# Moving elementwise work from VectorE to GpSimd in a two-block transformer layer: group norm, retention helpers and a 7/9 split of the head sum

## The chip, the cores and the metric

The kernel runs on the 8 cores of one Trainium2 chip. Each core works on one of the 8 sequences of the batch (4096 tokens of 1024 features); nothing is exchanged between cores. The metric is the device time of the slowest core in microseconds (us).

## The reference

One adaLN layer: a modulation vector made from `L0_c` scales and shifts the layer-normed input of two blocks, and gates what each adds to x.

```python
h = _layernorm(x) * (1 + ca) + sa
x = x + ga * attn_block(h)          # retention block
h = _layernorm(x) * (1 + cb) + sb
x = x + gb * ffn_block(h)           # attention over heads, then 8 experts

# retention block
xn = _ln(x, norm1_w, norm1_b)
q, k, v = heads(xn @ wq + bq), heads(xn @ wk + bk), heads(xn @ wv + bv)   # 16 heads of 64
ret = einsum('bhnm,bhmd->bhnd', (q @ k.T) * hd**-0.5 * Dmat, v)           # Dmat: causal decay
gn = ((ret - mu) / sqrt(var + EPS)) * gn_w + gn_b                         # over each head
x = x + (silu(xn @ wg + bg) * gn) @ wo + bo
x = x + (silu(u) * g) @ w_out + b_out      # u, g = split(_ln(x) @ w_in + b_in)

# attention over the 16 heads of one token
h = _rmsnorm(x, gamma1)
q = h @ Wq + bq
k, v = split(((h @ Wdown + bdown) @ Wup + bup))
att = softmax(einsum('bthd,btgd->bthg', q, k) / 8)
x = x + einsum('bthg,btgd->bthd', att, v) @ Wo + bo
x = x + einsum('btd,edf,bte->btf', h2, We, gate)
```

## The kernel before, in words

The program is a setup and four stages, one after the other with a barrier between: p1 (retention with its gate and output projection), p2 (the gated feed-forward), p3 (attention over heads), p4 (the experts). The order on every engine is the order in which the code issues instructions; `op` adds the waits. It keeps, for each buffer key, the last writer and the readers, and waits for them by semaphores; with `self_sems` each instruction of VectorE, ScalarE and GpSimd also waits for the one before it on its own engine. A key often stands for a whole buffer: both token halves of `wointm` have the key "wointm", and `gn16` has the key "gn16".

p1 works on 16 tiles of 256 tokens, each in two halves b of 128. Its loop for tile t issues: `head1(t+1)` (load, transpose, statistics of the next tile), `tailD(t-1)` (the retention of the previous tile: 8 calls of `retp`, two halves of four), then `tail1(t)` (projections q, k, v, g). Between its evictions `tail1` advances a generator by four steps at a time (`adv(4)`). The generator `gB` is the group norm of the previous tile for both halves (`gn1(0)`, then `gn1(1)`) followed by `headB_gen(t+1)`, the row statistics of the next tile. After that come `tailE(t-1)` (transposes of `wointm`, output projection) and `headB2(t+1)`. After the loop stand one bare `tailD`, one bare pair `gn1(0)`, `gn1(1)` and one `tailE`.

`retp` handles two feature chunks: scores (L992), their decay into `spt` on VectorE (L1001), q times its decay into `qt_bf` (L1007), scores times v (L1013), its eviction `intr` on ScalarE (L1021), the product of `qt_bf` and the running state `Gb` (L1025), the sum into `rettm` (L1035), k times v (L1043), the update of the state `G` in float32 (L1051) and its bf16 copy `Gb` (L1057).

`gn1` takes the sums over each head of `rettm` (L1065), squares them on ScalarE into `wointm` (L1069), sums again (L1072), makes mean and inverse deviation in `gn16` (to L1092), and then has five 128x1024 instructions (L1095, L1101, L1107, L1110, L1113). `headB_gen` begins with L761, L765, L769 and L772 on VectorE and Ln and Exp on ScalarE (L775, L778); its next Ln is L835. In `tail1` the q and k projections are L936 and their evictions on ScalarE L944, in two PSUM banks.

p3 works on 16 tiles of 256 tokens as well. `att_b(t, b)` does one half: 16 products of q with one head's k (L1710, alternately on VectorE and GpSimd) and 16 reductions on VectorE (L1715); softmax; then the weighted sum over the 16 heads g: a first product (L1742) and, for each further head, a product (L1750) and a sum (L1757). Heads 0 to 10 are summed by VectorE in `av3`, heads 11 to 15 by GpSimd in `av3g`; VectorE joins the two (L1759). The loop issues `head3(t)`, `proj3(t,0)`, `att_b(t-1,1)`, `proj3(t,1)`, `tail3(t-1)`, `att_b(t,0)`. So on VectorE a call with b = 0 is followed by `head3` of the next tile (which begins with L1563, L1565, L1567, L1569) and one with b = 1 by `tail3` (L1791), while GpSimd's next instructions are the first products of the next call.

Of the kernel before, what the change touches and what calls it, by code (L numbers as in the profile page):

```python
# [204 lines left out]
def build(nc, phases=4):  # L205
# [454 lines left out]
    def p1(c):  # L660
# [22 lines left out]
        def pbuf(t):  # L683
            if t % 2 == 0:
# [7 lines left out]
        A_ = lambda emit, rd=(), wr=(), ww=(): op("scalar", emit, waits=list(ww),  # L692
                                                 incs=[(sa, 1)], reads=rd, writes=wr)

        def mmg(mms, rd=(), wr=(), extra=()):
# [292 lines left out]
        def retp(b, jp):  # L988
# [10 lines left out]
            for hh in range(2):  # L999
# [6 lines left out]
                    rd=("st0e" if hh == 0 else "st1e",), wr=("spt",))  # L1006
            V(lambda e, b=b, j0=j0: e.tensor_tensor(  # L1007
                out=qt_bf[:].rearrange("p (c t) -> p c t", t=128),
# [41 lines left out]
            for dj in range(2):  # L1050
# [5 lines left out]
                    op0=ALU.mult, op1=ALU.add), rd=("ssum", "G"), wr=("G",))  # L1056
            V(lambda e, j0=j0: e.tensor_copy(  # L1057
                out=P["Gb"][:, 64 * j0:64 * (j0 + 2)],
# [3 lines left out]
        def gn1(b):  # L1062
# [31 lines left out]
            yield  # L1094
            V(lambda e, rb_=rb_: e.tensor_tensor(  # L1095
                out=gtmp[:].rearrange("p (h d) -> p h d", d=HD),
# [3 lines left out]
            yield  # L1100
            V(lambda e: e.tensor_tensor(  # L1101
                out=gtmp[:].rearrange("p (h d) -> p h d", d=HD),
# [3 lines left out]
            yield  # L1106
            V(lambda e: e.tensor_mul(out=gtmp[:], in0=gtmp[:], in1=P["gnwrep"][:]),  # L1107
              rd=("wointm",), wr=("wointm",))
            yield
            V(lambda e: e.tensor_add(out=gtmp[:], in0=gtmp[:], in1=P["gnbrep"][:]),  # L1110
              rd=("wointm",), wr=("wointm",))
            yield
            V(lambda e, b=b: e.tensor_mul(out=wointm[:, D * b:D * (b + 1)], in0=gtmp[:],  # L1113
              in1=gtm[:, D * b:D * (b + 1)]), rd=("wointm", "g"), wr=("wointm",))
            yield
# [367 lines left out]
    def p3(c):  # L1483
# [216 lines left out]
        def att_b(t, b):  # L1700
# [34 lines left out]
            for g in range(H):  # L1735
                eng = V if g < 11 else G_
                pr = prod3 if g < 11 else prod3g
                acc = av3 if g < 11 else av3g
                pk = "prod" if g < 11 else "prodg"
                ak = "av" if g < 11 else "avg"  # L1740
                if g in (0, 11):
                    eng(lambda e, g=g, kvb=kvb, acc=acc: e.tensor_tensor(  # L1742
                        out=acc[:].rearrange("p (h d) -> p h d", d=HD),
                        in0=attw[:].rearrange("p (h g) -> p h g", g=H)[
                            :, :, g:g + 1].broadcast_to([128, H, HD]),
                        in1=kvb[:, 128 * g + HD:128 * (g + 1)].unsqueeze(1)
                        .broadcast_to([128, H, HD]), op=ALU.mult),
                        rd=("attw", "kv3_%d" % b), wr=(ak,))
                else:
                    eng(lambda e, g=g, kvb=kvb, pr=pr: e.tensor_tensor(  # L1750
                        out=pr[:].rearrange("p (h d) -> p h d", d=HD),
                        in0=attw[:].rearrange("p (h g) -> p h g", g=H)[
                            :, :, g:g + 1].broadcast_to([128, H, HD]),
                        in1=kvb[:, 128 * g + HD:128 * (g + 1)].unsqueeze(1)
                        .broadcast_to([128, H, HD]), op=ALU.mult),
                        rd=("attw", "kv3_%d" % b), wr=(pk,))
                    eng(lambda e, pr=pr, acc=acc: e.tensor_add(  # L1757
                        out=acc[:], in0=acc[:], in1=pr[:]), rd=(pk, ak), wr=(ak,))
# [339 lines left out]
```

How the kernel before makes its waits and increments, by code:

```python
    def op(self, engine, emit, waits=(), incs=(), reads=(), writes=(), mark=None):  # L138
        if self.section is not None and self.section in SKIP:
            return
        if engine == "tensor":
            waits = list(waits) + [(s, s.c) for s in self.auto_tensor]
        is_dma = any(nn >= 16 for (_, nn) in incs)
        if is_dma:
            waits = list(waits) + [(s, s.c) for (s, _) in incs]
        ss = self.self_sems.get(engine)
        if ss is not None and not is_dma:
            waits = list(waits) + [(ss, ss.c)]
            if not any(s is ss for (s, _) in incs):
                incs = list(incs) + [(ss, 1)]
        waits = list(waits) + self.dep_waits(reads, writes)
        if engine == self.eng_name:
            for (s, v) in waits:
                if v > 0 and self._lastw.get(id(s), -1) < v:
                    self.eng.wait_ge(s.h, v)
                    self._lastw[id(s)] = v
            ins = emit(self.eng)
            for (s, nn) in incs:
                ins = ins.then_inc(s.h, nn)
        for (s, nn) in incs:
            s.c += nn
        if reads or writes:
            if mark is None:
                mark = ss if ss is not None else (incs[-1][0] if incs else None)
            self.register(reads, writes, mark)
```

## Time and profile before

| | us |
|---|---|
| median of 2 runs (9927.87 to 9940.74) | 9934.31 |
| the profiled execution | 9967.34 |
| its span on the slowest core | 9965.8 |
| spans of the 8 cores | 9873.2 to 9965.8 |
| stage p1 (660 to 2781) | 2121 |
| stage p3 (4637 to 8023) | 3386 |

The profile is that of one execution on its slowest core. PE is TensorE, PEld its weight loads, DVE is VectorE, ACT is ScalarE, POOL is GpSimd. Stage limits are read from the first instruction of each stage. A row of the order of time gives start, duration, engine, line and operation; the square brackets at its end give how long the engine stood idle before it and who released it.

### The profile page before, as it was taken

The page shows a single profiled execution, that of the slowest core. Times are in us where ns is not written, and L with a number is a line of the kernel's source. Part 1 is how long each engine was busy: PE and PEld are TensorE (multiplying, and loading weights), DVE is VectorE, ACT ScalarE, POOL GpSimd, SP SyncE. Part 2 cuts the span into 40 slices and gives each one's busy share as a digit, 9 for nine tenths or more (in the row PEclk, how much of TensorE's full clock was granted, in tenths as well). Part 3 has the DMA queues.
Part 4 walks back from the last instruction along what each step waited for, and adds up shares of the span by engine and source line. Part 5 has one row for each costly group of instructions (what it writes and reads, how often), then busy time and mean ns, then how long its engine had stood idle before and what let it go on. Part 6 is the DMA issues. An engine that isn't in the chain of part 4 may idle for free. (4 is left out here: it accounts for less than half of the span.)

```text
span 9965.8 us, 76435 instructions; the slowest of 8 cores (9873.2 to 9965.8 us)
## 1 busy us (share of the span) xinstructions
PE 4148.5 (42%) x21492; PEld 2127.7 (21%) x21732; DVE 4571.0 (46%) x7584; ACT 1185.7 (12%) x2333; POOL 1610.5 (16%) x726
## 2 busy tenths in 40 slices
PE   4315555555536665565111111111111155555666
PEld 4203333333312222222000010000000022222222
DVE  0015544444422111212878878778788822222222
ACT  0002222222211111111000000000000000000000
POOL 0000000000000000001534544445444400000000
PEclk9756666666667777776555555555555577777666
DMA  5460000000031222112000000000000022222221
GB/s 130 76 151 18 26 26 26 26 26 26 9 66 49 68 64 63 49 49 64 9 9 9 9 17 9 9 9 9 15 11 9 4 95 104 94 105 105 93 85 68
DMA packets 153931, 470.09 MB, mean 47 GB/s; under 512 B 36953, under 2 KB 86233, under 8 KB 130993
## 3 DMA queue, kind: packets, MB, share of 16 engines
q0 software_dynamic: 62752, 237.45, 8.8%
q1 hardware_dynamic: 85970, 218.30, 6.3%
q10 hardware_dynamic: 4800, 9.44, 0.3%
q8 instruction: 189, 3.10, 0.1%
q14 instruction: 220, 1.80, 0.1%
HBM read 408.73 MB, written 107.22 MB: 52 GB/s over the span
## 5 line engine op out<-in xcount | busy, mean ns | idle before, releaser
L2005 PE MATMUL pb<-he_bf,we_sb 128*128 128x512 bf16 x4008 | 965.5, 405 | 50.1 <-DVE he_bf L1990 44.8
L1750 DVE TENSOR_TENSOR prod<-attw,kvtm 128x1024 bf16<-128x1024 bf16 x320 | 715.2, 2235 | 35.5 <-DVE av L1757 2.8
L1382 PE MATMUL pb<-xt,winp_sb 128*128 128x512 bf16 x2752 | 665.8, 406 | 111.7 <-DVE xt L1373 106.8
L1757 DVE TENSOR_TENSOR av<-av,prod 128x1024 f32<-128x1024 f32 x320 | 642.1, 2006 | 33.4
L1710 POOL TENSOR_TENSOR prod3g<-qtm,kvtm 128x1024 bf16<-128x1024 bf16 x128 | 340.8, 2662 | 1440.0 <-DVE att L1715 1397.5
L2005 PEld LDWEIGHTS pb<-he_bf,we_sb 128*128 128x128 bf16 x4096 | 421.0, 103 | 594.4 <-issue 300.1
L1990 DVE TENSOR_TENSOR he_bf<-min_bf,gb 128x512 bf16<-128x512 bf16 x512 | 217.7, 425 | 686.4 <-PE pb L2005 537.5
L1415 PE MATMUL pb<-s_bf,woutb 128*128 128x512 bf16 x1384 | 391.3, 449 | 112.6 <-DVE hm L1419 67.0
L1685 PE MATMUL pb<-fWu_sb,z_bf 64*128 64x512 bf16 x128 | 61.7, 482 | 897.9 <-ACT kvtm L1695 660.9
L1382 PEld LDWEIGHTS pb<-xt,winp_sb 128*128 128x128 bf16 x2816 | 289.1, 103 | 491.2 <-issue 286.9
L1392 DVE SCALAR_TENSOR_TENSOR s_bf<-pb,v_cuv,su_bf 128x512 bf16<-128x512 f32 x176 | 132.1, 751 | 550.5 <-PE pb L1382 538.8
L1757 POOL TENSOR_TENSOR av3g<-av3g,prod3g 128x1024 f32<-128x1024 f32 x128 | 373.1, 2915 | 18.4
L1610 PE MATMUL pb<-identf,tmS 128*8 128x128 f32 x32 | 11.9, 371 | 855.6 <-DVE tmS L1608 855.6
L1710 POOL TENSOR_TENSOR prod3gb<-qtm,kvtm 128x1024 bf16<-128x1024 bf16 x128 | 343.4, 2683 | 91.3 <-DVE att L1715 86.7
L1750 POOL TENSOR_TENSOR prod3g<-attw,kvtm 128x1024 bf16<-128x1024 bf16 x128 | 348.6, 2723 | 18.3
L1264 POOL DMA_DIRECT2D winp_sb<-winp x1 | 0.9, 873 | 2128.5 <-POOLq L1204 2128.5
L1402 POOL DMA_DIRECT2D woutb<-woutbf_s x64 | 33.8, 529 | 1773.7 <-PE pb L1415 1595.8
L1997 POOL DMA_DIRECT2D we_sb<-webf_s x56 | 29.6, 529 | 1739.9 <-PE pb L2005 1739.9
L1658 PE MATMUL pb<-fWq_sb,hn_bf 128*128 128x512 bf16 x480 | 154.4, 478 | 293.9 <-DVE hn_bf L1647 293.0
L1425 DVE SCALAR_TENSOR_TENSOR x1c<-hm,v_ga,xfc 128x512 f32<-128x512 f32 x64 | 48.1, 752 | 491.9 <-DMA xfc<-xfm_s 490.0
L1548 PE MATMUL pb<-v_svB,x_bf 128*128 128x4 bf16 x256 | 11.6, 167 | 563.4 <-ACT x_bf L1545 563.4
L722 PE MATMUL pb<-identf,x_tm 128*128 128x128 f32 x128 | 40.0, 434 | 485.7 <-DMA x_tm<-x 387.8
(430 smaller groups left out, 7583.9 us busy)
## 6 DMA issues: line engine op xcount, KB each, us to landing
we_sb<-webf_s POOLq DMA_DIRECT2D x64, 2048.0 KB, 8.2
woutb<-woutbf_s POOLq DMA_DIRECT2D x64, 704.0 KB, 5.0
stage<-fWe POOLq DMA_DIRECT2D x8, 2048.0 KB, 15.8
webf_s<-stage SPq DMA_DIRECT2D x8, 2048.0 KB, 7.0
xfm_s<-x_fm SPq DMA_DIRECT2D x16, 1024.0 KB, 3.8
xb_s<-xb1t SPq DMA_DIRECT2D x16, 1024.0 KB, 4.4
xb<-xb_s SPq DMA_DIRECT2D x16, 1024.0 KB
xfc<-xfm_s SPq DMA_DIRECT2D x128, 128.0 KB
```

The lines of the kernel that those rows point to most:

```text
L722: mmg([(lambda e, j=2 * jp + q, pbx=pbx, q=q, xbuf=xbuf: e.transpose(pbx[:, 128 * q:128 * (q + 1)], xbuf[:, 128 * j:128 * (j + 1)], P["ide ...
L1382: mmg([(lambda e, j=j, ug=ug, kc=kc, bank=bank: e.matmul(bank[:, 0:TT2], winv[:, kc, 256 * j + 128 * ug:256 * j + 128 * (ug + 1)], xt2v[:, ...
L1392: V(lambda e, j=j: e.scalar_tensor_tensor(out=sv3[:, j, :], in0=pb[1][:, 0:TT2], scalar=P["cuv"][:, 2 * j + 1:2 * j + 2], in1=su_bf[:], op ...
L1415: mmg([(lambda e, j=j, wb_=wb_, bank=bank: e.matmul(bank[:, 0:TT2], wb_[:, 128 * j:128 * (j + 1)], sv3[:, j, :], start=(j == 0), stop=(j = ...
L1425: V(lambda e, oc=oc, xfc=xfc, x1c=x1c: e.scalar_tensor_tensor(out=x1c[:], in0=hm2[:], scalar=fm("ga")[:, oc:oc + 1], in1=xfc[:], op0=ALU.m ...
L1658: mmg([(lambda e, b=b, hf=hf, kc=kc, bank=bank: e.matmul(bank[:, 0:512], hnv[:, kc, 128 * b:128 * (b + 1)], wqv[:, kc, 512 * hf:512 * (hf ...
L1685: mmg([(lambda e, b=b, hf=hf, q2=q2, bank=bank: e.matmul(bank[:, 0:512], z_bf[:, 128 * b:128 * (b + 1)], fWu_sb[:, 1024 * hf + 512 * q2:10 ...
L1710: eng0(lambda e, g=g, qb=qb, kvb=kvb, pr0=pr0: e.tensor_tensor(out=pr0[:].rearrange("p (h d) -> p h d", d=HD), in0=qb, in1=kvb[:, 128 * g: ...
L1750: eng(lambda e, g=g, kvb=kvb, pr=pr: e.tensor_tensor(out=pr[:].rearrange("p (h d) -> p h d", d=HD), in0=attw[:].rearrange("p (h g) -> p h ...
L1757: eng(lambda e, pr=pr, acc=acc: e.tensor_add(out=acc[:], in0=acc[:], in1=pr[:]), rd=(pk, ak), wr=(ak,))
L1990: V(lambda e, x=e_, kc=kc, hev=hev: e.tensor_tensor(out=hev[:, kc, :].rearrange("p (f t) -> p f t", t=TT), in0=mvk[:, kc, :, :], in1=gbv[: ...
L2005: hev=hev: e.matmul(pb[oc][:, 0:512], wevv[:, kc, 128 * oc:128 * (oc + 1)], hev[:, kc, :], start=(x == 0 and kc == 0), stop=(x == 7 and kc ...
```

## The change

Line numbers behind the first edit are higher by 3 to 6 in the kernel after. In p1 a helper `G1` issues to GpSimd. Through it go `qt_bf` and `Gb` in `retp`, and the five long instructions of `gn1`. In p3 the weighted sum is split 7 heads to 9 instead of 11 to 5, so VectorE issues 13 instructions for it instead of 21, and GpSimd 17 instead of 9. No instruction is removed or added, and no buffer.

```diff
+        G1 = lambda emit, rd=(), wr=(), ww=(): op("gpsimd", emit, waits=list(ww),
+                                                 incs=[(S["g1"], 1)], reads=rd,
+                                                 writes=wr)
...
-            V(lambda e, b=b, j0=j0: e.tensor_tensor(
+            G1(lambda e, b=b, j0=j0: e.tensor_tensor(
                 out=qt_bf[:].rearrange("p (c t) -> p c t", t=128),
...
-            V(lambda e, j0=j0: e.tensor_copy(
+            G1(lambda e, j0=j0: e.tensor_copy(
                 out=P["Gb"][:, 64 * j0:64 * (j0 + 2)],
...
-            V(lambda e, rb_=rb_: e.tensor_tensor(
+            G1(lambda e, rb_=rb_, gtmp=gtmp: e.tensor_tensor(
...
                 op=ALU.mult), rd=("rettm", "gn16"), wr=("wointm",))
             yield
-            V(lambda e: e.tensor_tensor(
+            G1(lambda e, gtmp=gtmp: e.tensor_tensor(
...
                 op=ALU.subtract), rd=("wointm", "gn16"), wr=("wointm",))
             yield
-            V(lambda e: e.tensor_mul(out=gtmp[:], in0=gtmp[:], in1=P["gnwrep"][:]),
-              rd=("wointm",), wr=("wointm",))
+            G1(lambda e, gtmp=gtmp: e.tensor_mul(
+                out=gtmp[:], in0=gtmp[:], in1=P["gnwrep"][:]),
+                rd=("wointm",), wr=("wointm",))
             yield
-            V(lambda e: e.tensor_add(out=gtmp[:], in0=gtmp[:], in1=P["gnbrep"][:]),
-              rd=("wointm",), wr=("wointm",))
+            G1(lambda e, gtmp=gtmp: e.tensor_add(
+                out=gtmp[:], in0=gtmp[:], in1=P["gnbrep"][:]),
+                rd=("wointm",), wr=("wointm",))
             yield
-            V(lambda e, b=b: e.tensor_mul(out=wointm[:, D * b:D * (b + 1)], in0=gtmp[:],
-              in1=gtm[:, D * b:D * (b + 1)]), rd=("wointm", "g"), wr=("wointm",))
+            G1(lambda e, b=b, gtmp=gtmp: e.tensor_mul(
+                out=wointm[:, D * b:D * (b + 1)], in0=gtmp[:],
+                in1=gtm[:, D * b:D * (b + 1)]), rd=("wointm", "g"), wr=("wointm",))
...
-                eng = V if g < 11 else G_
-                pr = prod3 if g < 11 else prod3g
-                acc = av3 if g < 11 else av3g
-                pk = "prod" if g < 11 else "prodg"
-                ak = "av" if g < 11 else "avg"
-                if g in (0, 11):
+                eng = V if g < 7 else G_
+                pr = prod3 if g < 7 else prod3g
+                acc = av3 if g < 7 else av3g
+                pk = "prod" if g < 7 else "prodg"
+                ak = "av" if g < 7 else "avg"
+                if g in (0, 7):
```

VectorE at the end of a tile's retention in p1, before (the last call of `retp`, then the group norm's first sum; `sb_DTc` and `sb_GROWc` are the decay tables, `sb_GBLKc` the state's decay):

```order
L1001 TENSOR_TENSOR spt<-pb,sb_DTc 128x256 x2
L1007 TENSOR_TENSOR qt_bf<-qfm,sb_GROWc 128x256
L1035 TENSOR_TENSOR rettm<-intr,pb 128x2x64 x2
L1051 SCALAR_TENSOR_TENSOR v_G<-v_G,sb_GBLKc,pb 128x64 x2
L1057 CAST v_Gb<-v_G 128x128
L1065 TENSOR_REDUCE gn<-rettm 128x16
```

VectorE at the same place now:

```order
L1004 TENSOR_TENSOR spt<-pb,sb_DTc 128x256 x2
L1038 TENSOR_TENSOR rettm<-intr,pb 128x2x64 x2
L1054 SCALAR_TENSOR_TENSOR v_G<-v_G,sb_GBLKc,pb 128x64 x2
L1068 TENSOR_REDUCE gn<-rettm 128x16
L1075 TENSOR_REDUCE gn<-wointm 128x16
```

GpSimd at this place now (it had nothing in p1 before), on into the group norm of the first half:

```order
L1010 TENSOR_TENSOR qt_bf<-qfm,sb_GROWc 128x256
L1060 CAST v_Gb<-v_G 128x128
L1098 TENSOR_TENSOR wointm<-rettm,gn 128x1024
L1104 TENSOR_TENSOR wointm<-wointm,gn 128x1024
L1110 TENSOR_TENSOR wointm<-wointm,gnwrep 128x1024
L1114 TENSOR_TENSOR wointm<-wointm,gnbrep 128x1024
L1118 TENSOR_TENSOR wointm<-wointm,gtm 128x1024
```

The product for `qt_bf` and the cast to `Gb` alternate on GpSimd, eight pairs a tile; between two spt VectorE keeps only rettm and G. The five long instructions follow on GpSimd.

VectorE from the last step of the second half's statistics to `headB_gen`, before (`gn` is `gn16`, `tmT` the small statistics):

```order
L1092 TENSOR_TENSOR gn<-gn 128x16
L1095 TENSOR_TENSOR wointm<-rettm,gn 128x1024
L1101 TENSOR_TENSOR wointm<-wointm,gn 128x1024
L1107 TENSOR_TENSOR wointm<-wointm,gnwrep 128x1024
L1110 TENSOR_TENSOR wointm<-wointm,gnbrep 128x1024
L1113 TENSOR_TENSOR wointm<-wointm,gtm 128x1024
L761 TENSOR_SCALAR tmT<-pb 128x1
L765 TENSOR_SCALAR tmT<-pb 128x1
L769 TENSOR_TENSOR tmT<-tmT 128x1
```

VectorE at the same place now:

```order
L1095 TENSOR_TENSOR gn<-gn 128x16
L764 TENSOR_SCALAR tmT<-pb 128x1
L768 TENSOR_SCALAR tmT<-pb 128x1
L772 TENSOR_TENSOR tmT<-tmT 128x1
L775 TENSOR_TENSOR tmT<-tmT 128x1
```

The short instructions of `headB_gen` now follow the statistics directly, and GpSimd's five long ones have no place in VectorE's order any more.

## Rows read from the trace of the kernel before

**Rows 1.** Busy time by stage, p1 and p3 (columns in the first line).

```profile
core 2: us, PE busy (x) PEld busy (x) DVE busy (x) ACT busy (x) POOL busy (x), PEclk, DMA share, GB/s
...
660.00:2781.00 2121.00, 1111.19 (x7952) 692.66 (x7984) 1036.62 (x2870) 519.41 (x1105) 0.00 (x0) 0.68 0.07 26
...
4637.00:8023.00 3386.00, 543.79 (x2896) 268.04 (x2928) 2686.51 (x2820) 285.84 (x529) 1504.11 (x548) 0.55 0.04 12
```

**Rows 2.** Order of time, one weighted sum of p3 (start us, us, engine).

```profile
5369.70 1.23 DVE L1742 TENSOR_TENSOR av<-attw,kvtm 128x1024 f32<-128x1024 bf16 x1
...
5372.85 2.72 POOL L1750 TENSOR_TENSOR prod3g<-attw,kvtm 128x1024 bf16<-128x1024 bf16 x1
5373.90 2.76 DVE L1757 TENSOR_TENSOR av<-av,prod 128x1024 f32<-128x1024 f32 x1
5375.72 2.91 POOL L1757 TENSOR_TENSOR av3g<-av3g,prod3g 128x1024 f32<-128x1024 f32 x1
5376.76 2.95 DVE L1750 TENSOR_TENSOR prod<-attw,kvtm 128x1024 bf16<-128x1024 bf16 x1
...
5382.69 2.96 DVE L1750 TENSOR_TENSOR prod<-attw,kvtm 128x1024 bf16<-128x1024 bf16 x1
...
5396.67 2.79 POOL L1710 TENSOR_TENSOR prod3g<-qtm,kvtm 128x1024 bf16<-128x1024 bf16 x1 [0.27 <-POOL av3g L1757]
...
5403.70 1.23 DVE L1757 TENSOR_TENSOR av<-av,prod 128x1024 f32<-128x1024 f32 x1
...
5415.73 1.23 DVE L1759 TENSOR_TENSOR aotmB<-av,av3g 128x1024 bf16<-128x1024 f32 x1 [0.17 <-DVE av L1757]
```

**Rows 3.** Order of time, the first products of the first call of att_b.

```profile
4712.64 1.22 DVE L1715 TENSOR_REDUCE att<-prod3g 128x16 f32<-128x1024 bf16 x1 [0.76 <-POOL prod3g L1710]
4712.68 2.12 POOL L1710 TENSOR_TENSOR prod3gb<-qtm,kvtm 128x1024 bf16<-128x1024 bf16 x1
4713.96 1.38 DVE L1710 TENSOR_TENSOR prod3b<-qtm,kvtm 128x1024 bf16<-128x1024 bf16 x1
```

**Rows 4.** Order of time, head3 behind one weighted sum, tail3 behind the next.

```profile
5417.73 0.16 DVE L1567 TENSOR_TENSOR tmT<-tmT 128x1 f32<-128x1 f32 x1
...
5539.95 0.48 DVE L1791 SCALAR_TENSOR_TENSOR xf1t<-pb,v_f_bo,h_fm 128x256 f32<-128x256 f32 x1 [8.25 <-PE pb L1786]
```

**Rows 5.** Order of time, from one call of retp to the next.

```profile
1580.82 0.66 DVE L1051 SCALAR_TENSOR_TENSOR v_G<-v_G,sb_GBLKc,pb 128x64 f32<-128x64 f32 x2 [0.17 <-DVE rettm L1035]
...
1581.98 0.42 DVE L1001 TENSOR_TENSOR spt<-pb,sb_DTc 128x256 bf16<-128x256 f32 x1 [0.17 <-DVE v_Gb L1057]
...
1583.56 0.29 PE L1025 MATMUL pb<-v_Gb,qt_bf 64*128 64x64 bf16 x4
...
1584.34 0.29 DVE L1035 TENSOR_TENSOR rettm<-intr,pb 128x128 bf16<-128x128 bf16 x1 [0.93 <-ACT intr L1021]
```

**Rows 6.** One line's instructions: GpSimd's fills of constants at the program's start.

```profile
L2093 POOL MEMSET const-float32-0.0<- x1: 98/98/98, 0.5 to 0.5; 128x1 f32 x1
```

**Rows 7.** Order of time, gn1 and headB_gen in one tile of p1.

```profile
1619.17 1.23 DVE L1095 TENSOR_TENSOR wointm<-rettm,gn 128x1024 bf16<-128x1024 bf16 x1
...
1623.42 0.69 DVE L1113 TENSOR_TENSOR wointm<-wointm,gtm 128x1024 bf16<-128x1024 bf16 x1
1624.20 1.06 ACT L1069 ACTIVATE wointm<-rettm 128x1024 bf16<-128x1024 bf16 x1 [4.36 <-DVE wointm L1113]
...
1625.93 1.84 PE L936 MATMUL pb<-xt_bfB,w_wq 128*128 128x256 bf16 x8 [4.35 <-ACT qfm L944]
...
1633.72 0.16 DVE L761 TENSOR_SCALAR tmT<-pb 128x1 f32<-128x1 f32 x1
...
1635.94 1.62 PE L936 MATMUL pb<-xt_bfB,w_wk 128*128 128x256 bf16 x8 [3.27 <-ACT kfm L944]
...
1637.41 0.16 DVE L807 TENSOR_TENSOR tmT<-tmT 128x1 f32<-128x1 f32 x1
...
1639.38 0.16 DVE L831 SCALAR_TENSOR_TENSOR tmT<-tmT 128x1 f32<-128x1 f32 x1
1640.32 0.20 ACT L835 ACTIVATE tmT<-tmT 128x1 f32<-128x1 f32 x1
```

## The prediction

> **What bounds the kernel now.** I read the span of the eight cores first (9873 to 9966 us, no core stands apart), then the busy time by stage, then the order of time inside the two stages that the change touches. In the table by stage [rows 1] the reader is to see that the retention stage (p1) lasts 2121 us with VectorE busy for 1037 us and GpSimd for none, and the attention stage (p3) 3386 us with VectorE busy for 2687 and GpSimd for 1504. Everything else is untouched. So the question is whether p1 is bound by VectorE at all, and what GpSimd's work costs VectorE in p3.
>
> p3 first. In the order of time [rows 2] VectorE's products and sums of 128x1024 take 2.76 to 2.96 us while GpSimd works, and 1.23 us once GpSimd has stopped. They don't merely get slower: GpSimd's product of 5372.85 ends at 5375.57, and the VectorE sum that began at 5373.90 ends at 5376.66, 1.09 us later; GpSimd's sum, begun at 5375.72, ends at 5378.63, 1.97 us after that. The two engines take turns, one instruction each, 5.93 us for two of each (5376.76 to 5382.69). So while both have such work, VectorE's speed is set by GpSimd's. What does not take turns is a reduction: beside GpSimd it takes 1.22 us [rows 3].
>
> The Trainium skill, SBUF — State Buffer, "Who interferes with whom", states this as a rule: a VectorE instruction with two SBUF inputs and a GpSimd instruction that reads SBUF exclude each other for the whole instruction, and one with at most one SBUF input is left alone. By that rule short two-input instructions are held like long ones; rows 2 and 3 agree for long ones, and no row here has a short one beside GpSimd. By it the sum is the +147 us below, without it the first rival's +54.
>
> What GpSimd needs alone is shown once [rows 3]: at 4712.68, with only a reduction on VectorE, its 128x1024 product takes 2.12 us. The 2.72 to 2.91 of [rows 2] contain the wait for its turn.
>
> p1 is a serial chain: VectorE is busy for 49% of it, and between the parts it waits for TensorE and ScalarE.
>
> **The change part by part.**
>
> 1. The weighted sum over 16 heads goes from 11 + 5 to 7 + 9, in 32 calls of att_b. VectorE keeps 1 + 6x2 = 13 instructions (from 21), GpSimd gets 1 + 8x2 = 17 (from 9). Before, with the sum starting at 5369.70, the joining add starts at 5415.73: 46.0 us. Those 46.0 hold 11 turns of GpSimd (nine of the sum, and two products of the next call, from 5396.67) [rows 2] and then nine free VectorE instructions. Now: the third GpSimd instruction ends at 5378.63; ten more in turns take 5 x 5.93, so the 13th ends at 5408.3, 38.6 us after the start, and VectorE's 13th before that. Four remain for GpSimd alone. After getting its turn GpSimd's sum ran 1.97 us and its product 1.78 [rows 2]; I add 0.15 for a start that no wait hides, which gives 2.12 for the sum, as [rows 3] shows it alone, and 1.93 for the product. With gaps of 0.14: 2 x 2.12 + 2 x 1.93 + 4 x 0.14 = 8.7. The end is at 47.3, the add 0.1 later or less: +1.3 us. x 32 = **+40 us**. Bounds: if both engines ran freely, the sum would take 17 x (2.05 + 0.14) = 37.2 us, -8.8 x 32 = -282; if GpSimd alone keeps its 2.72 and 2.91, four last instructions take 11.8 instead of 8.7, +4.4 x 32 = +141.
>
> 2. The next call's first two products no longer lie inside the sum but behind it. After a call for b = 1 this is beside tail3, where VectorE waits 8.25 us for TensorE [rows 4]: free. After a call for b = 0 (15 with another head behind) it is beside head3, whose first two-input instruction starts 2.0 us behind the add's start [rows 4] and is only 0.16 long; its twin follows at once. GpSimd takes its turn when the add ends (+1.2), so the first is held until +3.2, 1.1 us; if GpSimd's second product gets in before the twin, it is 3.0 us in all, else some 1.4. head3 is a chain on VectorE, so nothing hides it. I take 2.2 x 15 = **+33 us**; bounds 0 and 45.
>
> 3. In retp the two products on qt and the cast to Gb leave VectorE (128 times). qt lay in the wait for intr (0.93 us) [rows 5]: worth nothing. The cast stood between G and the next spt: G ends at 1581.48, spt starts at 1581.98; without the cast only the usual 0.17 for its own semaphore remains: -0.33 x 128 = **-42 us**. This holds if GpSimd is in time. The product with Gb and qt starts 1.6 us after spt could start (1583.56 against 1581.98, so at +1.9 from G's end in the new order), and rettm would bear 0.4 more. GpSimd's shortest instruction is 0.10 us for one column [rows 6], its 1024 columns take 2.12; in proportion the cast (128) takes 0.35 and qt (256) 0.6, which with two gaps of 0.14 gives +1.25. If each took 2.12, it would be +4.5, over 2 us late: x 128 = +280. The new order's DVE instructions there have one operand in PSUM, so I let none of them take turns. Bounds: -64 (the whole 0.50 goes) to +280; I hold to the proportional value.
>
> 4. In gn1 five long instructions leave VectorE, where they take 4.94 us from the start of the first to the end of the last (1619.17 to 1624.11) [rows 7]. On GpSimd: 5 x 2.12 + 4 x 0.14 = 11.2. ScalarE's Square for b = 1 writes the same buffer key and waited already 4.36 us for the last of them; behind it in ScalarE's queue stand the evictions of q, and TensorE waited 4.35 us for those [rows 7]. Both now wait 6 us more. Then gn1 for b = 1: VectorE goes straight on to headB_gen (L761), which is 5 us gained, but GpSimd's next 11.2 us lie beside headB_gen's short instructions. Five of them (L769, L772, L786, L804, L807) have two SBUF inputs; each lets about one GpSimd instruction pass, so L807 ends near 11.5 us after the start instead of 3.9 (1633.72 to 1637.57). Balance for VectorE at L807: +6.1 - 5.0 + 7.7 = +8.8, +6 if VectorE wins one turn. The Ln of L835 follows 2.8 us later, with 0.8 to spare (L831 ends at 1639.54). So ScalarE passes on +5 to +8, and TensorE's k projections wait behind it, after which nothing waits until the tile ends: the delay goes through whole. +7 x 14 tiles = 98. Tile 15 has no headB_gen (+6), and the closing gn1 pair after the loop lies bare (2 x 6.2 = 12). Together **+116 us**. If short instructions are not held: TensorE's next stall (3.27 us, behind the Ln of L775) [rows 7] swallows part, +2.7 x 14 + 18 = +56. If GpSimd keeps 2.9 alone: about +165.
>
> Sum: 40 + 33 - 42 + 116 = +147 us on the profiled execution's 9967, or 10114. The median of the runs is 9934, 33 us lower, so 9934 + 147 = **10081**. It is +1.5%; a measurement here tells about 2% from no change.
>
> **The rivals.**
>
> Short instructions aren't held (only long streams collide): parts 2 and 4 become 0 and +56, the sum 40 - 42 + 56 = +54, 9988. For it: no row shows a short one held. Against it: in [rows 3] the product of 1.38 us, of a kind that takes 0.69 when free (as in rows 7), was held for the rest of a GpSimd instruction, so it is the whole instruction that excludes. The Trainium skill's rule from SBUF — State Buffer, weighed above, speaks against it too. Chance 0.22.
>
> GpSimd is as slow alone as its rows in p3 say (2.72 to 2.91): +141 + 45 - 42 + 165 = +309, 10243. For it: nearly all its rows in p3 against one of 2.12. Against it: the ends in [rows 2] fit turns to a tenth. The Trainium skill, GPSIMD Engine Reference, "3.1 Elementwise — side-by-side cycle accounting", gives 4497 ns for an fp32 add of 2048 elements; half of that, as an estimate, is 2.25, near the row; by it the four last instructions would take 9.6 instead of 8.7. The sum stands without it. Chance 0.19.
>
> The other side: taking turns is not what stretches VectorE's instructions, and the shorter VectorE list simply finishes beside GpSimd's. Then part 1 is -282, part 2 is 0, part 4 +56, part 3 -42: -268, 9666, faster by 2.7%. It decides as soon as GpSimd's 17 instructions take less than 46.0 us beside VectorE, that is 2.7 each. Against it: VectorE's drop from 2.95 to 1.23 in the very instruction after GpSimd's last. Chance 0.05.
>
> **How the numbers follow.** The forecast has 0.52; 0.02 is left for retp arriving late (slower). The range of 8 in 10 reaches down past the first rival to 9960 and up to the second, 10250. Slower by over 2% (above 10133) are the second rival (0.19), late retp (0.02) and the upper end of the forecast, some 0.07: 0.28. Faster by over 2% is the last rival, 0.05. The rest, 0.67, is within 2%.
>
> **What would show it.** In p3: VectorE's joining add waiting some 8 us for GpSimd, GpSimd's last four instructions of a sum near 2.1 us, the call 1.3 us longer; the first short products of head3 at 1 to 2 us instead of 0.16. In p1: the gap from G to spt at 0.17, Square waiting about 10 us, headB_gen's two-input instructions at about 2 us, a stage of some 2190 us instead of 2121. I am wrong if GpSimd's last four take 2.7 or more, if the short instructions stay at 0.16, or if rettm in retp waits for TensorE instead of intr.

## The result, and the profile after

The changed kernel takes 10079.91 us (median of 11 runs, 10016.81 to 10148.55) against 9931.04 us for the kernel before (median of 10, 9844.57 to 10039.19): a ratio of 1.0153, 95% interval 1.0105 to 1.0200. It is slower, by 149 us at the medians, where 147 were predicted; by the interval of the ratio it is 104 to 199 us. Its profiled execution took 10112.5 us.

The whole time scatters by about 1% from run to run, so the parts are compared by stages: p1 from VectorE's first fill to the first DMA of p2, p3 from its own first DMA to the first of p4, each as the median of eight cores. In the profile of before p1 is 2118 us, but its cores lie between 2107 and 2156; a kernel below (e2) has word for word the same p1 and shows 2106 to 2110 on all eight. The cores with a longer p1 show a lower granted clock there (0.64 on cores 6 and 7, with 2155 and 2156 us, against 0.68 on cores 2 to 5, with 2107 to 2109), so I take 2108, and for e6 below the quiet cores as well. After, p1 is 2222 us (+114) and p3 3447 instead of 3385 (+62). The stages that the change doesn't touch moved too (p2 by -25 us between the two profiles), so the parts, which add up to 176, need not match the 149 between the medians.

Busy time by stage, after, as in [rows 1]:

```profile
core 0: us, PE busy (x) PEld busy (x) DVE busy (x) ACT busy (x) POOL busy (x), PEclk, DMA share, GB/s
660.00:2895.00 2235.00, 1117.32 (x7984) 690.19 (x7984) 908.30 (x2454) 519.35 (x1105) 447.31 (x417) 0.66 0.07 25
4737.00:8183.00 3446.00, 548.33 (x2928) 266.23 (x2928) 2448.56 (x2564) 285.86 (x529) 2106.45 (x805) 0.55 0.04 12
```

VectorE lost 128 us of busy time in p1 and 238 in p3, and both stages became longer: VectorE's busy time was not the bound in either.

Order of time, one weighted sum of p3, after; answers to [rows 2]:

```profile
5598.49 1.23 DVE L1748 TENSOR_TENSOR av<-attw,kvtm 128x1024 f32<-128x1024 bf16 x1
...
5637.19 1.92 POOL L1756 TENSOR_TENSOR prod3g<-attw,kvtm 128x1024 bf16<-128x1024 bf16 x1
5639.26 2.12 POOL L1763 TENSOR_TENSOR av3g<-av3g,prod3g 128x1024 f32<-128x1024 f32 x1
5641.52 1.93 POOL L1756 TENSOR_TENSOR prod3g<-attw,kvtm 128x1024 bf16<-128x1024 bf16 x1
...
5643.59 2.12 POOL L1763 TENSOR_TENSOR av3g<-av3g,prod3g 128x1024 f32<-128x1024 f32 x1
5645.81 1.23 DVE L1765 TENSOR_TENSOR aotmB<-av,av3g 128x1024 bf16<-128x1024 f32 x1 [10.74 <-POOL av3g L1763]
```

As long as both engines have work they take turns as before; then VectorE is done and waits 10.74 us for GpSimd's last four instructions, 1.92, 2.12, 1.93 and 2.12 us. The joining add starts 47.3 us behind the start of the sum, instead of 46.0.

Order of time, head3 behind a call for b = 0, after; the first row is the joining add. Answers to [rows 4]:

```profile
5317.20 1.22 DVE L1765 TENSOR_TENSOR aotm<-av,av3g 128x1024 bf16<-128x1024 f32 x1 [10.74 <-POOL av3g L1763]
5317.36 3.04 POOL L1716 TENSOR_TENSOR prod3g<-qtm,kvtm 128x1024 bf16<-128x1024 bf16 x1 [0.27 <-POOL av3g L1763]
...
5319.19 1.22 DVE L1573 TENSOR_TENSOR tmT<-tmT 128x1 f32<-128x1 f32 x1
5320.52 0.16 DVE L1575 TENSOR_TENSOR tmT<-tmT 128x1 f32<-128x1 f32 x1
5320.54 2.12 POOL L1716 TENSOR_TENSOR prod3gb<-qtm,kvtm 128x1024 bf16<-128x1024 bf16 x1
...
5321.96 0.72 DVE L1587 TENSOR_TENSOR tmT<-tmT 128x1 f32<-128x1 f32 x1
```

A product of one column, 0.16 us when free, takes 1.22: it ends at 5320.41, with GpSimd's product (5320.40). Its twin slips in at 5320.52, 0.02 us ahead of GpSimd's next. A later one (L1587) pays 0.56. So it is in 14 of the 15 calls with another head behind; in one the first product takes 0.86.

Order of time, one tile of p1, after; answers to [rows 7]:

```profile
1532.70 2.12 POOL L1118 TENSOR_TENSOR wointm<-wointm,gtm 128x1024 bf16<-128x1024 bf16 x1
1534.91 1.06 ACT L1072 ACTIVATE wointm<-rettm 128x1024 bf16<-128x1024 bf16 x1 [10.23 <-POOL wointm L1118]
...
1536.64 1.87 PE L939 MATMUL pb<-xt_bf,w_wq 128*128 128x256 bf16 x8 [10.22 <-ACT qfm L947]
...
1539.84 1.49 DVE L772 TENSOR_TENSOR tmT<-tmT 128x1 f32<-128x1 f32 x1
...
1542.76 0.62 DVE L789 TENSOR_TENSOR tmT<-tmT 128x1 f32<-128x1 f32 x1
...
1544.66 0.98 DVE L807 TENSOR_TENSOR tmT<-tmT 128x1 f32<-128x1 f32 x1
...
1546.01 1.90 DVE L813 TENSOR_TENSOR tmT<-tmT 128x1 f32<-128x1 f32 x1
...
1548.03 2.12 POOL L1118 TENSOR_TENSOR wointm<-wointm,gtm 128x1024 bf16<-128x1024 bf16 x1
1548.33 1.83 DVE L821 TENSOR_TENSOR tmT<-tmT 128x1 f32<-128x1 f32 x1
...
1551.40 0.20 ACT L838 ACTIVATE tmT<-tmT 128x1 f32<-128x1 f32 x1 [5.79 <-DVE tmT L834]
...
1552.57 1.87 PE L939 MATMUL pb<-xt_bf,w_wk 128*128 128x256 bf16 x8 [5.48 <-ACT kfm L947]
1554.44 3.02 PE L957 MATMUL pb<-w_wv,xt_bf 128*128 128x512 bf16 x8
```

Three things are to be seen. Square of the second half (ACT L1072) waits 10.23 us for GpSimd instead of 4.36 for VectorE, and TensorE 10.22 behind it instead of 4.35. Then five of headB_gen's one-column products (L772, L789, L807, L813, L821) are held up to 1.90 us, and the k projection waits 5.48 us, where before it waited 3.27. And the eight matmuls of 1554.44 take 3.02 us, though the next such eight take 1.89 (1557.51). Busy time in the two stretches, with the granted clock:

```profile
1552.60:1557.50 4.90, 4.90 (x18) 2.50 (x19) 2.26 (x14) 1.14 (x4) 0.00 (x0) 0.58 0.00 0
1557.50:1559.40 1.90, 1.90 (x10) 0.88 (x9) 1.16 (x8) 0.60 (x1) 0.00 (x0) 1.00 0.00 0
```

Behind the wait the granted clock is 0.58 in the mean of 4.90 us, that is mostly the lower level (1.2 GHz), then 1.00 (2.4 GHz).

Order of time, one step of retp, after; answers to [rows 5]:

```profile
1491.56 0.66 DVE L1054 SCALAR_TENSOR_TENSOR v_G<-v_G,sb_GBLKc,pb 128x64 f32<-128x64 f32 x2 [0.24 <-DVE rettm L1038]
1492.39 0.42 DVE L1004 TENSOR_TENSOR spt<-pb,sb_DTc 128x256 bf16<-128x256 f32 x1 [0.17 <-DVE v_G L1054]
1492.41 0.29 POOL L1060 CAST v_Gb<-v_G 128x128 bf16<-128x128 f32 x1 [3.07 <-DVE v_G L1054]
1492.85 0.67 POOL L1010 TENSOR_TENSOR qt_bf<-qfm,sb_GROWc 128x256 bf16<-128x256 bf16 x1
```

The cast takes 0.29 us on GpSimd and lies beside spt; spt starts 0.17 behind G instead of 0.50. From G to G the undisturbed step is 4.18 us, before it was 4.45.

### The profile page after: what moved, and what is told of

The parts are those of the page before. It is cut to its first block and busy times, and to the rows that moved or that the text cites. A ratio compares the mean times of both kernels' runs of the same rounds, so it can differ in the third digit from the quotient of the medians.

```text
span 10111.0 us, 77181 instructions; the slowest of 8 cores (10017.2 to 10111.0 us)
## 1 busy us (share of the span) xinstructions
PE 4143.1 (41%) x21732; PEld 2116.4 (21%) x21732; DVE 4204.7 (42%) x6912; ACT 1185.6 (12%) x2333; POOL 2659.6 (26%) x1398
## 5 line engine op out<-in xcount | busy, mean ns | idle before, releaser
L1763 POOL TENSOR_TENSOR av3g<-av3g,prod3g 128x1024 f32<-128x1024 f32 x256 | 694.9, 2715 | 37.3 <-POOL prod3g L1756 0.9
L1756 POOL TENSOR_TENSOR prod3g<-attw,kvtm 128x1024 bf16<-128x1024 bf16 x256 | 646.2, 2524 | 37.3 <-POOL av3g L1748 0.4
L1756 DVE TENSOR_TENSOR prod<-attw,kvtm 128x1024 bf16<-128x1024 bf16 x192 | 560.3, 2918 | 20.1
L1763 DVE TENSOR_TENSOR av<-av,prod 128x1024 f32<-128x1024 f32 x192 | 530.2, 2762 | 21.1 <-DVE prod L1756 1.4
L1060 POOL CAST v_Gb<-v_G 128x128 bf16<-128x128 f32 x128 | 37.0, 289 | 1475.8 <-DVE v_G L1054 1429.5
L1616 PE MATMUL pb<-identf,tmS 128*8 128x128 f32 x32 | 11.9, 371 | 897.0 <-DVE tmS L1614 897.0
L1716 POOL TENSOR_TENSOR prod3gb<-qtm,kvtm 128x1024 bf16<-128x1024 bf16 x128 | 319.7, 2497 | 92.9 <-DVE att L1721 88.3
```

The lines of the kernel that those rows point to most:

```text
L1716: eng0(lambda e, g=g, qb=qb, kvb=kvb, pr0=pr0: e.tensor_tensor(out=pr0[:].rearrange("p (h d) -> p h d", d=HD), in0=qb, in1=kvb[:, 128 * g: ...
L1756: eng(lambda e, g=g, kvb=kvb, pr=pr: e.tensor_tensor(out=pr[:].rearrange("p (h d) -> p h d", d=HD), in0=attw[:].rearrange("p (h g) -> p h ...
L1763: eng(lambda e, pr=pr, acc=acc: e.tensor_add(out=acc[:], in0=acc[:], in1=pr[:]), rd=(pk, ak), wr=(ak,))
```

## The experiments

The theory: GpSimd and VectorE's instructions with two SBUF inputs exclude each other, one instruction with one, short ones too; p3 loses by GpSimd's longer list, p1 by a wait in ScalarE's queue and by held short instructions. The rivals: only one of these counts, or the moves are harmless and the loss comes from elsewhere. Here are the stages of every run (medians of eight cores, us; in brackets the cores' range where it is over 10):

| kernel | p1 | p3 | ratio to before (95%) |
|---|---|---|---|
| before | 2118 (2107 to 2156) | 3385 | |
| after | 2222 (2219 to 2248) | 3447 | 1.0153 (1.0105 to 1.0200) |
| e1 p1's edits alone | 2221 (2218 to 2239) | 3382 | 1.0145 (1.0055 to 1.0236) |
| e2 p3's edit alone | 2108 | 3452 | 1.0019 (0.9962 to 1.0075) |
| e3 retp alone | 2076 (2072 to 2106) | 3386 (3379 to 3394) | 0.9967 (0.9909 to 1.0025) |
| e4 gn1 alone | 2247 (2244 to 2276) | 3384 | 1.0160 (1.0071 to 1.0249) |
| e5 gn1's first half alone | 2192 | 3384 | one run |
| e6 gn1's second half alone | 2171 (2150 to 2214) | 3385 | two runs |
| e7 after, keys by half | 2115 | 3443 | one run |
| e8 before, keys by half | 2106 (2104 to 2133) | 3387 | one run |
| e9 sum on VectorE | 2115 (2105 to 2141) | 3262 | four runs, no interval |
| e10 headB_gen first | 2123 (2121 to 2131) | 3388 | one run |
| e11 retp + sum + keys | 2071 (2070 to 2089) | 3263 | 0.9856 (0.9783 to 0.9929) |
| e12 e11 + last score on VectorE | 2072 (2069 to 2089) | 3295 | 0.9886 (0.9822 to 0.9951) |

**The change taken apart: e1 to e4.** Each is the kernel before with one part of the change: e1 all of p1's, e2 the split 7 + 9, e3 qt and the cast, e4 the five instructions of gn1.

```diff
-                eng = V if g < 11 else G_
+                eng = V if g < 7 else G_
```

```diff
-            V(lambda e, j0=j0: e.tensor_copy(
+            G1(lambda e, j0=j0: e.tensor_copy(
```

(e2, and one of e3's two lines; e4 does the same to the five calls of gn1.)

> Only the edits in p1 (retp and gn1 on GpSimd); the weighted sum in p3 stays at 11 + 5. Theory (GpSimd and two-input VectorE instructions take turns, one with one; the delays of p1 and p3 are separate): p1, from its first memset on VectorE to the first DMA of p2, rises by the +104 us that the two full kernels differ by there (2118 to 2222, medians of the cores), p3 stays at 3385; whole time near 10030. Rival (the sum in p3 is what costs, p1 is only disturbed by where it starts): p1 within 30 us of 2118, whole time near 9940.

> Only the split 7 + 9 in p3; p1 as before. Theory (turns): p1 at 2118, p3 +62 us (3385 to 3447), of it about +40 from the calls (the joining add 47.3 us behind the start of the sum instead of 46.0) and about +20 from head3's first short products, held by the next call's two GpSimd products; whole time near 9995. Rival (both engines run freely, so the smaller VectorE list pays): p3 -280, whole time near 9660. Rival (GpSimd alone keeps 2.8 us): p3 +180.

> Only qt and the cast to Gb on GpSimd, the normalisation and the split as before. Theory (the cast leaves VectorE's chain, GpSimd is in time): one step of retp 4.18 us instead of 4.45, so p1 -34 us (bounds -64 and -20); whole time near 9900. Rival (GpSimd's small instructions come late or hold VectorE's): p1 unchanged or up to +280.

> Only the five long instructions of gn1 on GpSimd, for both halves; retp and the split as before. Theory (ScalarE's Square for the second half waits 6 us longer for the shared buffer's key, headB_gen's short two-input products are then held, and TensorE stands and runs slower afterwards): p1 +138 us (the +104 of all p1 edits and the 34 that retp gives back), a tile about 9.2 us longer between the first reduction and the next tile's first spt; whole time near 10070. Rival (short instructions not held, the second wait swallowed): p1 +56, whole time near 9990.

The stages are independent: e1 gives p1 2221 and leaves p3, e2 gives p3 3452 (+67) and leaves p1. Inside p1, e3 alone brings -32 (2108 to 2076) and e4 alone costs +139 (2108 to 2247); together 107, against the 113 of e1, so 6 us are not accounted for. Only gn1 and the split cost; retp's edit is a gain. This rests on the stage times of one profile each, eight cores apiece: the whole times of e2 and e3 (the table) don't tell these kernels from before. The four were forecast with the stage times of the changed kernel at hand, so their agreement shows that the parts separate, not that their sizes were foreseen.

Where e4's 139 us lie is shown by what TensorE waited for. Waits of TensorE (us in total, times, longest), first of a kernel with before's p1 (e2, core 4):

```profile
PE pb L936 <- ACT qfm L944: 94.4, 32, 4.4
PE pb L936 <- ACT kfm L944: 48.1, 15, 3.7
...
PE pb L1121 <- DVE wointm L1113: 22.9, 1, 22.9
```

and of e4 (core 2):

```profile
PE pb L939 <- ACT qfm L947: 188.9, 32, 10.5
PE pb L939 <- ACT kfm L947: 71.0, 15, 5.3
...
PE pb L1127 <- POOL wointm L1118: 34.2, 1, 34.2
```

The wait behind Square grew by 94.5 us, the one behind headB_gen by 22.9, the closing pair of gn1 by 11.3: 128.7 in all. Then the matmuls themselves, groups of TensorE by line in the same two runs (busy us, mean ns):

```profile
L954 PE MATMUL pb<-w_wv,xt_bf 128*128 128x512 bf16 x256 | 62.1, 387 | 0.0
L954 PE MATMUL pb<-w_wv,xt_bfB 128*128 128x512 bf16 x256 | 60.5, 379 | 0.0
```

```profile
L957 PE MATMUL pb<-w_wv,xt_bf 128*128 128x512 bf16 x256 | 71.8, 430 | 0.0
L957 PE MATMUL pb<-w_wv,xt_bfB 128*128 128x512 bf16 x256 | 70.8, 426 | 0.0
```

v's projection, which follows the second wait, takes 20.0 us more; q's and k's take 13.9 less (330.5 against 344.4 in the same view). Together with the waits that is 134.8 of 139; the output projection (L1145, now L1151) takes 4.1 less, so some 8 us stay open.

**Which of the two causes: e5, e6, e7, e8.** e5 and e6 move only one half of gn1. e7 is the changed kernel with a second gn16 and a key for each half of wointm, e8 the same for the kernel before.

```diff
+            GV = G1 if b == 0 else V
-            G1(lambda e, rb_=rb_, gtmp=gtmp: e.tensor_tensor(
+            GV(lambda e, rb_=rb_, gtmp=gtmp: e.tensor_tensor(
```

```diff
+            gnb = gn16 if b == 0 else gn16B
-               rd=("rettm",), wr=("wointm",))
+               rd=("rettm",), wr=("wointm%d" % b,))
```

> Only the first half's five long instructions of gn1 on GpSimd; the second half's stay on VectorE, as do retp and the split. p1 of the kernel before is 2107 us on its quietest cores, with both halves moved 2246. Theory (two causes, the wait for the shared keys and the holding of headB_gen): the wait for the keys alone is left; Square for the second half waits about 10.2 us instead of 4.4, headB_gen's short products stay at 0.16: +6 us a tile, p1 about 2200 (+90). Rival (nearly all comes from headB_gen being held): p1 within 30 us of 2107.

> Only the second half's five long instructions of gn1 on GpSimd. Theory (two causes): the key's wait is gone, Square waits 4.4 us as before; VectorE reaches headB_gen 5 us earlier, where five short products of two SBUF inputs are held 0.6 to 1.9 us each beside GpSimd, 7 us in all: +2 us a tile, and what TensorE's slower clock adds, p1 about 2140 to 2150. Rival (short instructions cost nothing beside GpSimd, the key's wait is all): -5 us a tile as far as TensorE lets it, p1 about 2060 to 2107.

> The changed kernel whole, but with gn16 doubled (a tile for each half) and a key for each half of wointm, so that nothing of the second half waits for the first half's GpSimd instructions. Theory (the shared keys carry some two thirds of the loss in p1): Square and the second reduction wait no longer for GpSimd, ScalarE's evictions of q come up to 10 us earlier; headB_gen is still held, and now by ten GpSimd instructions in a row (20.5 us): p1 from 2220 to about 2130 to 2170; p3 as in the changed kernel, 3448. Rival (the holding of short instructions carries the loss): p1 stays above 2200.

> The kernel before with gn16 doubled and a key for each half of wointm, everything else as it was (all of gn1 on VectorE). Theory (the wait for the shared key already cost something before the change: Square for the second half waited 4.36 us for VectorE's last product, and TensorE 4.35 us behind it): that wait goes, up to 4.35 x 15 = -65 us of p1, of which the wait for headB_gen behind it may swallow half: p1 2107 to between 2045 and 2075. Rival (VectorE's own list, not the key, sets the tile): p1 within 15 us of 2107.

e5, which has the longer key wait and no held instructions, costs 84 us; Square waits 10.24 us in it. e6, with held instructions and no key wait, costs 43 on its quietest cores (2151). In e5 headB_gen's products stay at 0.16, and in e6 Square waits 4.36 as before. The sum is 127 against the 139 of both: two causes, nearly additive, the key's about two thirds. Both rivals (all by the one, all by the other) fall.

e7 confirms it the other way round: without the shared keys p1 falls from 2222 to 2115, which is more than I expected (2130 to 2170). The kernel to set it against is e11 below, whose p1 differs from e7's by the five instructions of gn1 alone and takes 2071: without the shared keys gn1 on GpSimd costs 44 us instead of 139. In TensorE's waits (core 0 of each) the one behind headB_gen is 116.5 us instead of 42.4, the closing pair of gn1 27.9 instead of 17.0, and the one behind Square 78.7 instead of 111.9: the held instructions are the larger part of what is left, not all of it. Held are headB_gen's products and now also the second half's statistics. Order of time in e7, start us, us, and one line's instructions (ns min/median/max):

```profile
1611.32 1.90 POOL L1100 TENSOR_TENSOR wointm<-rettm,gn 128x1024 bf16<-128x1024 bf16 x1 [5.95 <-DVE gn L1097]
1611.98 1.06 ACT L1074 ACTIVATE wointm<-rettm 128x1024 bf16<-128x1024 bf16 x1
...
1615.68 1.90 DVE L1087 SCALAR_TENSOR_TENSOR gn16B<-gn16B 128x16 f32<-128x16 f32 x1
...
L1087 DVE SCALAR_TENSOR_TENSOR gn<-gn x16: 176/176/176, 828.6 to 2737.2; 128x16 f32<-128x16 f32 x16
L1087 DVE SCALAR_TENSOR_TENSOR gn16B<-gn16B x16: 1897/1901/1910, 835.5 to 2744.2; 128x16 f32<-128x16 f32 x16
```

Square starts while GpSimd is at its first product, with no wait. The same 16-column instruction takes 0.176 us sixteen times of sixteen when GpSimd is idle and 1.9 sixteen times of sixteen beside it.

e8 was a miss. Before the change the key made ScalarE wait 4.36 us and TensorE 4.35; taking the key away brings nothing (2106 against 2108). Of ScalarE's waits in e8 (core 1) one line says why; before, on core 1, this wait was 25.3 us, and Square's wait, which is gone, 70.5:

```profile
ACT gn16B L1088 <- DVE gn16B L1084: 91.2, 16, 8.2
```

Square goes earlier, and the Ln behind it in the same queue now waits for VectorE, which is still busy with the first half's five products. Before the change the key's wait was covered by VectorE's own list; it became bare when those products moved to an engine that takes 11 us for them.

**What GpSimd's share in p3 is worth: e9.** All 16 heads of the weighted sum on VectorE, the last sum written to its place, no joining add.

```diff
-                eng = V if g < 11 else G_
+                eng = V if g < H else G_
```

> The kernel before with all 16 heads of the weighted sum on VectorE (16 + 0), the last sum written straight to its place, no joining add. Theory (turns: a pair of VectorE and a pair of GpSimd instructions take 5.93 us together, so GpSimd's share makes nothing faster): 31 instructions at 1.33 us (1.23 and its gap) = 41.2, and about 3.2 for the two GpSimd products of the next call that get in between, 44.4 us a call against 46.0 to the joining add and 47.3 to its end: -2.9 x 32 = -93 us of p3, 3385 to about 3290. Rival (the engines run beside each other and VectorE is only slower for some other reason): p3 rises, by up to 10 more instructions of 2.86 us and 32 calls, +500 us or more.

p3 falls by 123 us (3385 to 3262); 93 were expected, and the rival foresaw a rise. GpSimd's help was worth less than nothing even at 11 + 5: two instructions of each take 5.93 us in turns, four on VectorE alone 4 x 1.33 = 5.3 (1.23 and a gap of 0.10). The sum now takes 41.1 us (rows of e11 below, from 5312.02 to 5351.90 + 1.23) where before the joining add ended 47.3 behind the start: -6.1. Of this 1.49 is given back, seen in the line that subtracts the maximum, one line's instructions of before and of e9:

```profile
L1721 DVE TENSOR_TENSOR att<-att,s x32: 424/426/426, 4739.8 to 7955.0; 128x256 f32<-128x256 f32 x32
```

```profile
L1721 DVE TENSOR_TENSOR att<-att,s x32: 426/1912/2201, 4775.2 to 7868.9; 128x256 f32<-128x256 f32 x32
```

That leaves -4.6 a call, or -148 in 32; the profiles show -123. Most of the other 25 us is in tail3: the wait of its first instruction (L1791) for TensorE, 8.26 us in nearly every tile before, is 9.60 in e9, and the line waits 221.5 us in all instead of 192.5 (core 0 of each). The chain before it starts behind the last product of the weighted sum, so the joining add that is left out after a call for b = 1 had been covered. The expectation fell short because it had set 3.2 us for two products of the next call inside the sum; they run before it (rows of e11).

**The order of the two pieces: e10.** headB_gen ahead of gn1 in the interleaving. gn1's last product then reads a gate that g's projection has already overwritten with the following tile's, so this kernel serves for its time alone.

```diff
-            gB = chain2(gnall() if t > 0 else None,
-                        headB_gen(t + 1) if t + 1 < NT1 else None)
+            gB = chain2(headB_gen(t + 1) if t + 1 < NT1 else None,
+                        gnall() if t > 0 else None)
```

> The kernel before with the two pieces that are interleaved into the projections of a tile swapped: headB_gen of the next tile first, gn1 of the last tile behind it. Theory (TensorE waits in the projections because ScalarE's evictions stand behind instructions that wait for VectorE): with the long instructions last, the waits of 2.2, 4.35 and 3.27 us at the projections go or move to where the gate's projection covers them: p1 -140 to -40 us. Rival (the waits only move behind, to woin1): p1 within 20 us of 2107.

p1 2123 (+15): the theory of a gain of 40 to 140 falls, and the rival's time holds. The waits only move, though not to where the rival put them (woin1, the transposes of `wointm`). TensorE's waits at the q and k projections go from 96.4 and 47.9 us (before, core 3) to 14.6 and 11.9 (e10, core 0), and those at the transposes of k (L974) from 65.4 to 222.7.

**The version that beats both: e11, and a step too far: e12.** e11 keeps the one edit of the change that gains (retp), undoes the other two, and puts the whole sum on VectorE; it also has the keys by half. e12 moves one more product of the scores back to VectorE.

```diff
-                eng0 = V if g % 2 == 0 else G_
+                eng0 = V if g % 2 == 0 or g == H - 1 else G_
```

> The kernel before with qt and the cast to Gb on GpSimd, the whole weighted sum on VectorE (16 + 0), a gn16 and a key for each half of wointm, gn1 on VectorE. Theory (three separate gains): p1 -32 for retp and what the keys alone bring (0 to -62), p3 -123 as measured with the sum alone: together -155 to -215, some 9750 to 9810, a ratio of 0.978 to 0.985. Rival (p2 or p4 gives the gain back, or the gains overlap): ratio above 0.99.

> The kernel of the last run (retp on GpSimd, the whole sum on VectorE, keys by half), and in att_b also the product of the last of the 16 heads of the scores on VectorE, so that GpSimd's list for the scores ends one product earlier. Theory (a short instruction of two SBUF inputs is held while GpSimd works): the subtraction of the maximum, 128x256 in two SBUF inputs, is held by that last product and takes 1.91 us at the median, 0.43 where it is not; it goes to 0.43, -1.49 a call, the wait of 0.17 before the last reduction goes, and one product of 0.69 and its gap of 0.1 is added: -0.87 x 32 = -28 us, p3 3263 to 3235. Rival (1.91 is what this instruction needs by itself): p3 +0.6 x 32 = +20, 3283.

e11: p1 2071, p3 3263, ratio 0.9856 (0.9783 to 0.9929), median 9767.85 us against 9913.51 for before beside it. The theory named 0.978 to 0.985, which the interval covers and the ratio just misses; the gains of e3 (-32) and e9 (-123) add up as -37 and -122. Order of time in e11:

```profile
5312.02 1.23 DVE L1750 TENSOR_TENSOR av<-attw,kvtm 128x1024 f32<-128x1024 bf16 x1
...
5351.90 1.23 DVE L1767 TENSOR_TENSOR aotmB<-av,prod 128x1024 bf16<-128x1024 f32 x1
...
5401.13 0.42 DVE L1727 TENSOR_REDUCE s<-att 128x16 f32<-128x256 f32 x1
5401.18 2.11 POOL L1718 TENSOR_TENSOR prod3gb<-qtm,kvtm 128x1024 bf16<-128x1024 bf16 x1 [0.89 <-DVE att L1723]
5401.66 1.91 DVE L1729 TENSOR_TENSOR att<-att,s 128x256 f32<-128x256 f32 x1
```

GpSimd's product ends at 5403.29, the subtraction at 5403.57: it is held. But I had taken this product for the last head of the same call. It is the next call's second one, which begins as soon as its buffer is free. e12 shows it: with the last head on VectorE the subtraction still takes 1.91 us, beside the same product, and the head moved takes 1.09:

```profile
5064.77 1.09 DVE L1718 TENSOR_TENSOR prod3gb<-qtm,kvtm 128x1024 bf16<-128x1024 bf16 x1
...
5067.34 2.11 POOL L1718 TENSOR_TENSOR prod3gb<-qtm,kvtm 128x1024 bf16<-128x1024 bf16 x1 [2.02 <-DVE att L1723]
5067.82 1.91 DVE L1729 TENSOR_TENSOR att<-att,s 128x256 f32<-128x256 f32 x1
```

1.09 + 0.10 - 0.17 = 1.02, x 32 = +33; p3 rose by 32. The edit left the cause in place, so this run decides nothing between the theory and its rival; that the subtraction needs 0.43 by itself is shown by before's 32 rows above. Holding GpSimd back until the subtraction is through, by estimate worth up to 1.5 x 32 = 48 us, was not tried.

## Why the prediction was right

The time came out at 10079.91 where 10081 was forecast. That the two lie 1 us apart is luck: the parts of the forecast sum to +147, the stages show +176, most of the difference is gn1's term (+139 for +116), and in the medians about as much was given back in stages that the change doesn't touch. What was right is the mechanism (turns in p3, held short products, a longer wait behind the shared key), not each size. Point by point:

- **Part 1, the split (+40).** The call's end at 47.3 us behind the sum's start was predicted and is what the rows show; GpSimd's last four at 2.12 and 1.93 came out at 2.12 and 1.92 to 1.93. The wait of the joining add is 10.74 us where "some 8" was said; that changes nothing, since it is the time from VectorE's end, not from the start. Over all 32 calls the joining add starts 43 us later.
- **Part 2, head3 (+33).** The mechanism was right, the size not. The first product is held 1.06 (1.1 said), another 0.56: 1.6 a call, 24 us in 15. The 2.2 taken lay between two cases, GpSimd's second product getting in before the twin (3.0) or not (1.4); by 0.02 us it doesn't. Parts 1 and 2 with these figures make 67; p3 shows 62 (after) and 67 (e2).
- **Part 3, retp (-42).** The gap from G to spt fell by 0.33 as said, but ahead of G the gap to rettm grew from 0.17 to 0.24, so that a step gains 0.27 instead of 0.33: -34, and e3 shows -32. "In time" held: the cast takes 0.29 (0.35 estimated), qt 0.67 (0.6).
- **Part 4, gn1 (+116).** This is the term that was too small: e4 shows +139. The waits of TensorE in the loop are +117 (94.5 + 22.9), where 98 + 6 were said, that is 7.8 a tile instead of 7; the closing pair is +11.3 (12 said). What the working had no term for at all is TensorE's clock behind a longer wait: v's projection +20, the others -14. And it had the wrong products held. Of the five that it counted, two (now L775, L810) slip in at 0.16 right behind a held one, and three pay 1.49, 0.62 and 0.98; the dearest, L813 and L821 (1.90 and 1.83), it had left out of its count, though they too read two SBUF inputs. The holds come to 6.0 us in this tile where 7.7 were said, so the count came near by luck.
- **The rivals.** Short instructions not held (0.22): excluded by L813, L821 and e7's L1087. GpSimd alone at 2.7 to 2.9 (0.19): excluded by the last four rows of the sum. No taking of turns (0.05): excluded by e2, where p3 rises by 67 instead of falling, and by e9, where it falls when VectorE gets more.

The Trainium skill, SBUF — State Buffer, "Who interferes with whom", says of the lock that it holds for the whole instruction; the trace after agrees (one column takes 1.90 us instead of 0.16 and ends with GpSimd's instruction). The same section counts copies and tensor_scalar forms with a single SBUF input among those that take the pair when they run in a two-port mode; the prediction left that out. In e7 a tensor_scalar of 16 columns (L1081) takes 0.82 us at the median beside GpSimd and 0.176 without.

One question the prediction did not put to its own rows: whether GpSimd's share in p3 paid at all. [rows 2] already held the comparison, 5.93 us for two instructions of each against 1.23 and a gap for one of VectorE's alone; I used it only to price the move, and e9 shows that the opposite move pays.

## What to carry to other kernels

Where two engines exclude each other, moving work from the fast to the slow one buys nothing while both are busy and costs in full once the fast one has run out: compare the time of a pair in turns with the same work on one engine before splitting a list. A short instruction on a critical chain is the worst neighbour for a long one on the other engine, since it pays the long one's whole rest; let the second engine work beside reductions (1.22 us beside GpSimd, [rows 3]) or beside instructions with one of their two inputs in PSUM (spt, 0.42 us beside GpSimd's cast as without it). And before moving a producer to a slower engine, look for keys that cover more than one buffer: a wait that was covered before (e8: worth nothing) can become the largest single cost (e5: 84 us).

## What the runs showed of the hardware that was not expected

- GpSimd's 128x1024 instructions in which one value of an operand serves 64 neighbouring columns (the products of the weighted sum, the first two of gn1) take 1.90 to 1.93 us when nothing holds them. Its sums, its plain products and the products of the scores, which repeat a row of 64 columns, take 2.11 to 2.12, the cast of 128x128 0.29, the product of 128x256 0.67.
- A single-input tensor_scalar of 16 columns is held beside GpSimd (0.82 instead of 0.176 us at the median), while those of one column stay at 0.15 to 0.21 (in e7, L793 and L796). No run here varied the width, so where the border lies is open.
- Who starts first decides who pays: in e11's scores VectorE's product of 0.69 us begins 0.04 us ahead of GpSimd's and keeps its 0.69, while GpSimd's shows 2.62 to 2.63 instead of 2.11; 0.3 us the other way round, VectorE's shows 2.35 (5392.45) and GpSimd's 2.11.
